# One transposition of the shift per sequence, values one key tile at a time, and two small vector operations on ScalarE, in the first attention over the context

**Profiler page.** One profiled execution on the slowest core, in us unless ns is written; L12 is line 12 of the kernel. 1 busy time (PEld: TensorE's weight loads), 2 busy tenths in 40 slices (PEclk: granted clock), 3 DMA queues, 4 the chain that ended last, 5 costly groups with the idle time before them and its releaser, 6 DMA issues. The chain is left out here.

```text
span 1797.2 us, 30753 instructions
## 1 busy us (share of the span) xinstructions
PE 1482.1 (82%) x11670; PEld 1121.7 (62%) x11670; DVE 806.6 (45%) x2290; ACT 685.2 (38%) x1411; POOL 459.6 (26%) x437
## 2 busy tenths in 40 slices
PE   3989995488888899999999945998688888819992
PEld 2556653166666666888888823655466666619991
DVE  4655553456777532222222225666466665511111
ACT  1543450356556411222222213555555555503330
POOL 0211110001133453566666510111101111030003
PEclk9999997589999999999999967899899999959996
DMA  6432332687777213777777634455676666239992
GB/s 244 129 122 78 122 104 86 137 150 129 118 123 133 64 53 97 202 200 190 192 206 198 150 108 96 97 124 125 108 134 108 112 111 108 34 92 363 346 340 80
DMA packets 256670, 256.57 MB, mean 143 GB/s; under 512 B 117572, under 2 KB 230108, under 8 KB 251036
## 3 DMA queue, kind: packets, MB, share of 16 engines
q1 hardware_dynamic: 212508, 223.68, 48.7%
q0 software_dynamic: 41152, 28.50, 8.5%
q10 hardware_dynamic: 2880, 2.62, 0.4%
HBM read 197.31 MB, written 57.20 MB: 142 GB/s over the span
## 5 line engine op out<-in xcount | busy, mean ns | idle before, releaser
L2736 PE MATMUL cross_ps_score<-cross_q,cross_k 128*128 128x250 f32 x1024 | 223.5, 376 | 0.8 <-DVE cross_q L3151 0.8
L2736 PEld LDWEIGHTS cross_ps_score<-cross_q,cross_k 128*128 128x128 f32 x1024 | 195.6, 191 | 23.9 <-DVE cross_q L3151 1.0
L3160 DVE TENSOR_TENSOR cross_prob<-cross_act_,cross_ps_score 128x250 f32<-128x250 f32 x128 | 53.2, 416 | 268.3 <-ACT cross_act_ L2856 268.3
L3239 POOL DMA_INDIRECT x_sum<-cross_ye,cross_token x64 | 128.6, 2009 | 80.8 <-ACT cross_ye L2862 68.6
L1754 ACT ACTIVATE layer_parts<-layer_ps_prob 128x400 f32<-128x400 f32 (+1 forms) x192 | 95.7, 505 | 87.4 <-PE layer_ps_prob L1577 85.0
L2883 DVE TENSOR_REDUCE cross_nmax<-cross_ps_score 100x2 f32<-100x722 f32 x128 | 111.6, 903 | 33.1 <-PE cross_ps_score L2503 32.7
L2766 ACT ACTIVATE cross_prob<-cross_ps_prob 128x400 f32<-128x400 f32 (+1 forms) x192 | 94.7, 505 | 61.0 <-PE cross_ps_prob L2537 59.1
L2748 PE MATMUL cross_ps_prob<-cross_val,cross_prob 128*125 128x256 f32 x512 | 115.8, 379 | 0.0
L2856 ACT ACTIVATE cross_act_<-cross_ps_score 128x250 f32<-128x250 f32 x128 | 48.5, 379 | 167.8 <-PE cross_ps_score L2736 167.8
L2748 PEld LDWEIGHTS cross_ps_prob<-cross_val,cross_prob 128*125 128x125 f32 x512 | 93.5, 188 | 12.8
L3229 POOL DMA_INDIRECT cross_xe<-ln_rows,cross_token x64 | 79.6, 1244 | 81.8 <-PE cross_ps_misc L2722 57.5
(11 more groups left out here) (398 smaller groups left out, 2959.1 us busy)
## 6 DMA issues: line engine op xcount, KB each, us to landing
experts_w<-in_w SPq DMA_DIRECT2D x40, 1024.0 KB, 5.9
k_stack<-mixer_part SPq DMA_DIRECT2D x32, 541.5 KB, 3.6
cross_k<-in_wg SPq DMA_DIRECT2D x32, 512.0 KB, 5.9
cross_k<-in_wu SPq DMA_DIRECT2D x32, 512.0 KB, 7.0
cross_val<-in_wd SPq DMA_DIRECT2D x32, 512.0 KB, 5.3
cross_k<-k_stack SPq DMA_DIRECT2D x32, 270.8 KB
layer_stacks<-k_stack SPq DMA_DIRECT2D x32, 270.8 KB, 5.1
mixer_ctx<-in_ctx_t POOLq DMA_DIRECT2D x16, 361.0 KB, 4.4
```

The costliest lines, as they stand in the source:

```text
L2736: ins = nc.tensor.matmul(ps_pre[m][:, side, 0:CAP], w[s][:, k, m * P:(m + 1) * P], xt[s][:, k, :], start=(k == 0), stop=(k == KD - 1))
L3239: g.indirect_dma_start(prog.x_sum, bass.IndirectOffsetOnAxis(token[:, 2 * e + t:2 * e + t + 1], 0), ye[s][:, t, :], None, compute_op=ALU.a ...
```

**Old kernel.**

| | before |
|---|---|
| time, median of 3 | 1799.7 us (1798.59 to 1804.45) |
| profiled execution's own time | 1798.92 us |
| span of the profile | 1797.2 us |
| PE busy | 1482.1 us (82%) |
| DVE busy | 806.6 us (45%) |
| ACT busy | 685.2 us (38%) |
| POOL busy | 459.6 us (26%) |

**Task.**

```python
def _L0_xattn_ref(query, key, value, Wq, bq, Wk, bk, Wv, bv, Wo, bo):
    q = _split_heads(query @ Wq.T + bq, B)
    k = _split_heads(key @ Wk.T + bk, B)
    v = _split_heads(value @ Wv.T + bv, B)
    scores = jnp.einsum('bhqd,bhkd->bhqk', q, k) * inv_sqrt_d
    weights = jax.nn.softmax(scores, axis=-1)
    out = jnp.einsum('bhqk,bhkd->bhqd', weights, v)
    out = out.transpose(0, 2, 1, 3).reshape(B, -1, NUM_HEADS * DIM_HEAD)
    return out @ Wo.T + bo
...
xn = _l2norm(xf)
group_scores = xn @ _l2norm(group_centroids).T
expert_scores = xn @ _l2norm(expert_centroids).T + bias
```

**Change tried.**

- The shift of a sequence is transposed once for all 16 heads, in slot 11 of the sequence before, into score bank 3 instead of `ps_misc`; ScalarE still copies it in two halves, the second one slot into the sequence.
- The values are made one tile each in slots 9, 10 and 11. The score units move to slots 0 and 2 to 8.
- `turn_normal`, `logits` and `positions` use `ps_misc` instead of score bank 3; `to_rows`, `turn` and `project` move one slot later, `normalise` one slot earlier.
- The squares of the normalised row and the scaling of the logits go from VectorE to ScalarE.

```diff
-    SCORE_AT = {1: 0, 2: 1, 4: 2, 5: 3, 6: 4, 8: 5, 9: 6, 10: 7}
+    SCORE_AT = {0: 0, 2: 1, 3: 2, 4: 3, 5: 4, 6: 5, 7: 6, 8: 7}
     AV_AT = {4: 0, 7: 1, 10: 2}
-    LAST_AV, SHIFT_B, ROWS, TURN, OUT, SHIFT_A = 1, 2, 3, 5, 7, 9
-    STATS, NORMAL, LOGITS, SOFTEN = 8, 11, 1, 8
-    ROUTE_AT = (0, 2, 4, 6, 8, 10, 12, 14, 16, 20, 23, 25, 27, 29, 31, 33)
+    LAST_AV, SHIFT_B, SCALED, ROWS, TURN, OUT, SHIFT = 1, 0, 3, 4, 6, 8, 11
+    STATS, NORMAL, SQUARES, TURN_NORMAL, LOGITS, SOFTEN = 9, 10, 11, 11, 2, 8
+    VALUES_AT = {9: 0, 10: 1, 11: 2}
+    ROUTE_AT = (0, 2, 4, 6, 8, 10, 12, 14, 16, 20, 23, 25, 27, 28, 30, 32)
...
+                    elif b > 0 and u == 0:
+                        pe.wait_ge(a_val, NKT * b - 1)
                     elif b > 0:
                         pe.wait_ge(a_val, NKT * b)
+                        pe.wait_ge(a_shift, 2 * b)
...
+                def values(b, t):
+                    s, (at, rows_) = b % 2, KEYS[t]
+                    if t == 0:
+                        pe.wait_ge(src_in[s], 16 * (b // 2 + 1))
+                        pe.wait_ge(v_max, NU * b + NU - 1)
+                    if t == 2:
+                        pe.wait_ge(v_max, NU * b + NU)
+                    for k in range(KD):
+                        ins = nc.tensor.matmul(ps_score[0:rows_, t, 0:D], src[s][:, k, at:at + rows_],
+                                               prog.w("x0_wv", KD)[:, k, :], start=(k == 0), stop=(k == KD - 1))
+                    ins.then_inc(pe_val, 1)
...
+                def shift_rows(b):
+                    pe.wait_ge(v_split, b + 1)
+                    nc.tensor.transpose(ps_score[:, 3, :].bitcast(BF16)[SHIFT_ROW:P, 0:T],
+                                        split[b % 2][:].rearrange("t a h -> t (a h)"), ident_b[0:T, 0:T]
+                                        ).then_inc(pe_shift, 1)
...
                     pe.wait_ge(a_acc, b + 1)
+                    if b > 0:
+                        pe.wait_ge(a_scaled, b)
+                    if counted_group(b + 1) is not None:
+                        pe.wait_ge(v_pos, counted_group(b + 1) + 1)
...
                 for b in range(B):
                     for k in range(NPU):
                         prob_unit(b, k)
-                        if k == LOGITS and b >= 2:
-                            logits(b - 2, spare_bank)
-                            if counted_group(b) is not None:
-                                positions(counted_group(b), spare_bank)
                         if k == LAST_AV and b > 0:
                             weigh_values(b - 1, NQ - 1)
+                        if k == LOGITS and b >= 2:
+                            logits(b - 2, ps_misc)
+                            if counted_group(b) is not None:
+                                positions(counted_group(b), ps_misc)
                         if k in AV_AT:
                             weigh_values(b, AV_AT[k])
-                        if k == SHIFT_B:
-                            pe.wait_ge(a_shift[0], b + 1)
-                            shift_rows(b, 1)
                         if k == ROWS and b > 0:
-                            pe.wait_ge(a_shift[1], b + 1)
                             to_rows(b - 1)
                         if k == TURN and b > 0:
                             turn(b - 1)
@@ -2660,30 +2663,20 @@
                             project(b - 1)
                         if b + 1 < B:
                             if k in SCORE_AT:
-                                if SCORE_AT[k] == 1 and b >= 2:
-                                    pe.wait_ge(v_scaled, b - 1)
-                                    if counted_group(b) is not None:
-                                        pe.wait_ge(v_pos, counted_group(b) + 1)
                                 score_unit(b + 1, SCORE_AT[k])
-                            if k == SHIFT_A:
-                                if b > 0:
-                                    pe.wait_ge(v_out, b)
-                                else:
-                                    pe.wait_ge(a_shift[1], 1)
-                                shift_rows(b + 1, 0)
-                    if b + 1 < B:
-                        values(b + 1)
-                    if b > 0:
-                        turn_normal(b - 1, spare_bank)
+                            if k == SHIFT:
+                                shift_rows(b + 1)
+                            if k in VALUES_AT:
+                                values(b + 1, VALUES_AT[k])
+                        if k == TURN_NORMAL and b > 0:
+                            turn_normal(b - 1, ps_misc)
...
+                def squares(c):
+                    act.wait_ge(v_norm, c + 1)
+                    if c > 0:
+                        act.wait_ge(a_square, c)
+                    nc.scalar.activation(sq[:], xf[:, c % 2, :], ACT.Square, accum_out=length[:, 0, c % 2:c % 2 + 1]
+                                         ).then_inc(a_square, 1)
+
+                def scaled(c, bank):
+                    act.wait_ge(g_inverse, c + 1)
+                    act.wait_ge(pe_logits, c + 1)
+                    nc.scalar.activation(sc[:, c % G, :], bank[0:T, LOGIT_COLS:LOGIT_COLS + NC_], ACT.Copy,
+                                         scale=length[:, 2, c % 2:c % 2 + 1]).then_inc(a_scaled, 1)
...
                 for b in range(B):
                     for k in range(NPU):
                         exp(b, k)
                         if k == SHIFT_B:
                             shift_rows(b, 1)
-                        if k == SHIFT_A and b + 1 < B:
-                            shift_rows(b + 1, 0)
+                            values(b, NKT - 1)
+                            if b >= 2:
+                                turn_normal(b - 2, ps_misc)
                         if k == LAST_AV and b > 0:
                             keep_acc(b - 1)
+                        if k == SCALED and b >= 2:
+                            scaled(b - 2, ps_misc)
                         if k == TURN and b > 0:
                             turn(b - 1)
                         if k == SOFTEN and b + 1 < B and counted_group(b + 1) is not None:
                             soften(counted_group(b + 1))
-                    if b + 1 < B:
-                        values(b + 1)
-                    if b > 0:
-                        turn_normal(b - 1, spare_bank)
+                        if k == SHIFT and b + 1 < B:
+                            shift_rows(b + 1, 0)
+                        if k - 1 in VALUES_AT and b + 1 < B:
+                            values(b + 1, VALUES_AT[k - 1])
+                        if k == SQUARES and b > 0:
+                            squares(b - 1)
...
+                    if u + 1 == NU:
+                        split_shift(b)
+
+                def split_shift(b):
+                    ve.wait_ge(v_max, (b + 1) * NU)
+                    nc.vector.tensor_copy(split[b % 2][:, 0, :], nmax[b % 2][:]).then_inc(v_coarse, 1)
+                    ve.wait_ge(v_coarse, b + 1)
+                    nc.vector.tensor_tensor(split[b % 2][:, 1, :], nmax[b % 2][:], split[b % 2][:, 0, :], ALU.subtract
+                                            ).then_inc(v_split, 1)
...
+                        if k == SCALED and b >= 2 and counted_group(b) is not None:
+                            ve.wait_ge(a_scaled, b - 1)
+                            route(counted_group(b), POS_PART, ps_misc)
                         if k == ROWS and b > 0:
                             to_rows(b - 1)
-                        if k == LOGITS and b >= 2:
-                            if counted_group(b) is not None:
-                                ve.wait_ge(pe_pos, counted_group(b) + 1)
-                            scaled(b - 2, spare_bank)
-                            if counted_group(b) is not None:
-                                route(counted_group(b), POS_PART, spare_bank)
                         if k == OUT and b > 0:
                             project(b - 1)
+                        if b + 1 < B and k in SCORE_AT:
+                            score_unit(b + 1, SCORE_AT[k])
                         if k == STATS and b > 0:
                             moments(b - 1)
-                        if b + 1 < B:
-                            if k in SCORE_AT:
-                                score_unit(b + 1, SCORE_AT[k])
                         if k == NORMAL and b > 0:
                             normalise(b - 1)
-                            squares(b - 1)
...
```

More of the change, by code:

```diff
@@ L2287, in stage_cross_experts @@
         g_base, pe_score, v_max = sem("g_base"), sem("pe_score"), sem("v_max")
-        v_coarse, v_split, pe_shift, a_shift = (pair(n) for n in ("v_coarse", "v_split", "pe_shift", "a_shift"))
+        v_coarse, v_split, pe_shift, a_shift = (sem(n) for n in ("v_coarse", "v_split", "pe_shift", "a_shift"))
         pe_val, a_val, pe_prob, a_prob, pe_av, a_acc = (
@@ L2296, in stage_cross_experts @@
```

(75 more changed lines are left out.)

**Estimate beforehand.** The prediction took a 16.0 us loop through the keys' load to set the pace: +1.0 us for seven late sequences and -0.2 us for six early ones, +7 - 1, so +6 us, 1806 us, 8 times in 10 between 1788 and 1816.

**Effect.** Run time stayed within half a per cent, up by 0.44%.

The changed kernel takes 1810.6 us (median), the kernel before beside it 1802.3 us: the ratio is 1.0044, with a 95% interval of 1.0034 to 1.0055, so about 8 us slower (one execution of the kernel before took 3098.16 us; it moves neither the median nor the ratio). The profiled execution took 1815.83 us with a span of 1814.1 us, at the upper end of the kernel's times (1801.74 to 1815.56), so the two profiles lie 17 us apart, twice the measured difference.

What follows compares the result with a forecast made beforehand.

Steps and rivals of the forecast that it cites:

- Slower, about 1806 us: Whole kernel: +6 us in all, from +7 in late and -1 in early sequences; slower by over 0.3% had chance 0.43.
- The loop as the pace of a sequence: From one sequence's unit 4 to the next's: a loop through the keys' load, 16.0 us, sets the pace.
- five steps: Unit 4; 2.9 us to residual sum; 4.5 to normalised row; 0.4 to load's issue; 8.3 to keys' use.
- 1.6 us more between unit 4 and the residual sum: In the loop: two more probability units, 2 times 0.33 us, and two more score units, 2 times 0.49 us.
- +1.0 us in each late sequence: Seven late sequences, GpSimd scatters ahead of the root: about 1.6 us added, part coming back, +1.0 us each.
- -0.2 us in each early sequence: Six earlier sequences, where slot order holds the load instead of GpSimd's root: -0.2 us each.
- A fixed 8.3 us from the load's issue to the use of its keys: Last part of the loop: 8.3 us from the key load's issue until the keys are used.
- the strongest way to a faster time: Landing shortens with earlier issue, TensorE's order binds: 0.7 us back in some 14 sequences, about 1790 us; faster by over 0.3%: 0.31.
- The removed wait of 0.7 us a sequence: Row transposition's wait for ScalarE's shift copy, 0.7 us a sequence, is removed but lies outside the loop.
- VectorE's relief: VectorE's relief by the squares and the scaling is off the path; no size given.

Runs made afterwards that it cites:

- the first experiments: The earliest follow-up runs, beginning with the changed kernel with the second key half's load ahead of the store of the normalised rows: ratio 0.9996 to the kernel before.

**Why the prediction was right, and what it mis-sized.**

**The main cause.** The changed kernel is 0.44% slower, for the most part because it puts more of TensorE's work between the score unit that first needs the second half of the keys (unit 4) and the residual sum, in a loop in which the next load of keys waits for the normalised row made from that sum. In an undisturbed sequence this stretch went from 2.9 to 4.05 us. In the first half of the stage the earlier place of the normalisation gives it back; in the second half GpSimd's two indirect stores ahead of the reciprocal root hold the row at 4.5 us behind the sum (in six of seven periods), and the periods there grew by 10.4 us in sum (112.4 to 122.8), against 2.0 us won in six earlier ones. Letting the load go without waiting for the row's store took the loss away (ratio 0.9996 instead of 1.0044). The same edit makes the kernel before 0.16% faster too, so 0.32% of the 0.44%, some 6 of 8 us, are shown to come through this wait. Moving the indirect stores out of the way, behind the root and clear of the load both, made the changed kernel faster than the one before (0.9972), with the longer stretch still in it. That the added work makes the row late is read from the timelines. The runs that varied the stretch alone don't confirm its price in the time: with a longer stretch in the kernel before the ratio was 1.0007.

**Slower, about 1806 us** (seven late sequences with +1.0 us each, six early ones with -0.2). The direction and the mechanism held. Measured: 1810.6 us beside 1802.3, +8 us where +6 was forecast. That the sum came so near is in part luck: two terms of the late sequences were too large and one was left out, as is said below, and 3.1 us of growth behind the last period (in the profiles) were no part of it.

**The loop as the pace of a sequence.** The forecast took it from five steps that add up to the period of 16.0 us. That is no evidence by itself: steps cut out of a period always add up to it. Right in the changed kernel: work put in the place of 9 us of its waits for keys changed nothing (1.0047), and without the load's wait for the row it was 0.48% faster. Overstated for the kernel before: letting its load go earlier gained only 0.16%. TensorE then never waited for keys in the 13 periods, and the seven late ones still took 16.0 us in the mean (16.1 before), 15.3 in an undisturbed sequence.

**1.6 us more between unit 4 and the residual sum.** Mis-sized: 1.1 us, for two probability units and two score units. The sum took each unit's busy time, 0.33 and 0.48 us (by its row; it says 0.49), but neighbouring units overlap: from start to start in the changed kernel's timeline a probability unit adds 0.18 to 0.27 us and a score unit 0.32. The turn of the rows, 0.19 us, moved into the stretch too, which the forecast had left out.

**+1.0 us in each late sequence** (with indirect stores of GpSimd ahead of the root). The forecast was 1.6 us more, of which 0.6 should come back. Mis-sized: the mean is +1.5 us, +1.9 in the stretch from unit 4 to the residual sum and -0.4 in that from there to the row. Only 1.1 of the 1.9 are there in an undisturbed sequence; the rest came from disturbed ones, which the forecast had left out. Most of the growth lies in the first four of the seven late periods, among them one with a 4.5 us wait for keys, and TensorE's clock fell to 1.2 GHz for parts of two of them (0.79 and 0.83 over 8 us, 1.00 before). The share of the clock isn't settled: the level over this stretch of 128 us bounds it at 3.8 us, and filling the wait with work left the clock at 0.97. "TensorE: Matmul & The Clock Gate" (the Trainium skill, Part 1: The HAM clock gate) has the clock set by how busy the engine has been lately. The trace agrees in so far as both drops follow waits (1.78 and 4.46 us), but two other waits of 1.9 us were followed by none.

**-0.2 us in each early sequence** (without such stores). About right: -0.3. The residual sum came 1.3 us later, the row followed it 1.2 us sooner (4.3 to 3.1), and the keys were used 0.4 us sooner behind their load's issue (8.2 to 7.8).

**A fixed 8.3 us from the load's issue to the use of its keys.** Wrong as a constant. The mean is 7.9 to 8.0 us before and after, with single values from 7.1 to 10.1, but with the load issued 1.9 us earlier it was 9.0, and with the root moved ahead of all four stores 8.8; with the stores held back it was 7.9. So the strongest way to a faster time, keys that land sooner when asked for sooner, ran the other way in the changed kernel wherever indirect stores were in flight. The kernel before, with its load 2.5 us earlier, didn't show this: its keys had landed each time before they were needed. "DMA: Bandwidth & Descriptors" (the Trainium skill, Queues, rings and completion order) says that a DMA engine takes turns between the queues that have work. The difference between 8.8 and 7.9 us agrees with that, though no run took the stores away altogether.

**The removed wait of 0.7 us a sequence doesn't count.** Right: TensorE's wait for ScalarE's copy of the shift went (10.3 us in the stage), and the time rose.

**VectorE's relief is off the path.** Right: with the squares and the scaling back on VectorE the ratio was 1.0036 (1.0023 to 1.0049), which overlaps that of the whole change (1.0034 to 1.0055).

**What stays open.** How much of the loss is clock and how much waiting. Over 28 executions of the changed kernel the mean clock was 0.927 in the median, over 28 of the kernel before, run beside the first experiments, 0.930; within the changed kernel's executions a clock lower by 0.010 went with 14 us more. From these numbers, some 4 of the 8 us may go with the clock, an estimate; whether the waits bring the clock down or the lower clock brings the waits isn't shown, and the run that freed the load had a low clock too (0.9285 in the median) and no loss. Open is also whether the kernel before would gain as much from the stores' later place, which wasn't tried. Two runs that shortened the loop by moving slots (score units a slot later, 1.0080; projection a slot earlier, 1.0038) made their late periods shorter by 6.5 and 2.9 us in sum, but each made TensorE wait for VectorE's maxima, 20.0 and 13.5 us, so that their times don't decide anything on it.

**What to carry to other kernels.**

Where a load is issued behind a store in one queue's program order, the load has that store's whole chain ahead of it; look for the way from the data's first use back to the next load's issue. Its steps always add up to the period, so the sum shows nothing; what shows a loop is that each step waits for the one before it, and that the time falls when one of these waits is taken out, as it did here in the changed kernel (0.48%) and hardly in the one before (0.16%). A change that removes waits elsewhere is judged by what it adds to that loop. Freeing one step of it pays only if the next one doesn't stretch: moving the root alone won nothing, moving root and stores won 0.7% over the changed kernel.

**What the runs showed of the hardware that was not expected.**

- Small indirect stores of GpSimd beside a load of queries and keys (150 KB and, in three parts, 541 KB) went with 0.9 us more from the load's issue to its use (8.8 against 7.9 us in the mean of seven sequences).
- The granted clock fell to half in a stage in which TensorE worked all along but for short waits, the first time after one of 1.78 us, while waits of 1.93 and 1.94 us in the same stage were followed by no drop.
- The times of one kernel spread with the clock: over repeated executions of the changed kernel the mean clock went from 0.922 (1815.6 us) to 0.932 (1801.7 us).
